# Adding the last term of a mixture-of-experts block by accumulating transfers on GpSimd's queue instead of on VectorE

## What was changed

While the experts still run, after its last load of expert input, SyncE now stores seven of the eight parts of `x_sb` to the output. For those seven passes VectorE's last addition goes away: GpSimd issues a transfer that adds the gated sum in `y_got` onto the output in DRAM. The eighth pass is as it was: VectorE adds, SyncE stores.

```diff
+                BY_DMA = tuple(range(NPASS - 1))
...
                 def _(sp):
...
                         on_groups(sp, step)
+                        for i in BY_DMA:
+                            sp.dma_start(out_v[:, i * HC:(i + 1) * HC, :], x_pass(i)).then_inc(sem("rows_out"), 16)
                         for par in range(2):
                             sp.wait_ge(sem(f"y_stored{par}"), NG // 2 * 16 * GS)
                         for i in range(NPASS):
                             sp.dma_start(y_got[0][i][:], y_v[:, 0, i * HC:(i + 1) * HC, :]).then_inc(sem(f"y_loaded{i}"), 16)
-                        for i in range(NPASS):
-                            sp.wait_ge(sem("out_ready"), i + 1)
-                            sp.dma_start(out_v[:, i * HC:(i + 1) * HC, :], x_pass(i)).then_inc(sem("out_stored"), 16)
-                        sp.wait_ge(sem("out_stored"), 16 * NPASS)
+                        sp.wait_ge(sem("out_ready"), 1)
+                        sp.dma_start(out_v[:, (NPASS - 1) * HC:, :], x_pass(NPASS - 1)).then_inc(sem("out_stored"), 16)
+                        sp.wait_ge(sem("out_stored"), 16)
...
                         on_groups(pool, lambda g, j, w, e: scatter(g, j % 2))
+                        pool.wait_ge(sem("rows_out"), 16 * len(BY_DMA))
+                        for i in BY_DMA:
+                            pool.wait_ge(sem("combine_step"), steps_before(i + 1))
+                            pool.dma_start(out_v[:, i * HC:(i + 1) * HC, :], y_got[0][i][:], accum_op=ALU.add).then_inc(sem("rows_added"), 16)
+                        pool.wait_ge(sem("rows_added"), 16 * len(BY_DMA))
...
                             dve.wait_ge(sem("combine_step"), steps_before(i + 1))
-                            dve.tensor_tensor(x_pass(i), x_pass(i), y0, ALU.add).then_inc(sem("out_ready"), 1)
+                            if i not in BY_DMA:
+                                dve.tensor_tensor(x_pass(i), x_pass(i), y0, ALU.add).then_inc(sem("out_ready"), 1)
```

## The computation

```python
    h = jax.nn.gelu(jnp.einsum('ecd,edh->ech', disp, w1) + b1[:, None, :], approximate=False)
    y = jnp.einsum('ech,ehd->ecd', h, w2) + b2[:, None, :]
    yk = y[e_flat, p_flat]
    w = gvals.reshape(-1).astype(x.dtype)
    out = (yk * w[:, None]).reshape(N, K, D).sum(axis=1)      # N = 4096 tokens, K = 2, D = 128
...
    x = x + ga * attention(h)
    h = _layernorm(x, axis=-1) * (1 + cb) + sb
    x = x + gb * ffn(h)
```

## Baseline

| what | before |
|---|---|
| time, median of 3 runs | 739.9 us (739.82 to 741.62) |
| the profiled execution's own time | 739.03 us |
| its span | 737.3 us |
| PE busy | 708.7 us (96%) |
| DVE busy | 547.6 us (74%) |
| ACT busy | 384.2 us (52%) |
| POOL busy | 336.5 us (46%) |
| mean granted TensorE clock | 0.993 |

### Its profile

One profiled execution on the slowest core, in us unless ns is written; L12 is line 12 of the kernel. 1 busy time (PEld: TensorE's weight loads), 2 busy tenths in 40 slices (PEclk: granted clock), 3 DMA queues, 4 the chain that ended last, 5 costly groups with the idle time before them and its releaser, 6 DMA issues. The chain is left out here.

```text
span 737.3 us, 27606 instructions
## 1 busy us (share of the span) xinstructions
PE 708.7 (96%) x11581; PEld 613.6 (83%) x11581; DVE 547.6 (74%) x1684; ACT 384.2 (52%) x740; POOL 336.5 (46%) x630
## 2 busy tenths in 40 slices
PE   7999999999999999999999999999998789999996
PEld 6778888888888888888888888878887779999994
DVE  6587888888888888888888878878875355665417
ACT  4655665666555566556665556655652135444310
POOL 3002445455554444545555544445446405555550
PEclk9999999999999999999999999999999999999998
DMA  9983000000000000000000000000000144554128
GB/s 248 366 309 119 10 10 10 10 10 11 10 14 14 10 10 10 11 9 11 9 11 10 16 12 10 11 10 10 10 10 14 40 156 150 156 165 126 54 86 296
DMA packets 32707, 47.27 MB, mean 64 GB/s; under 512 B 4132, under 2 KB 20168, under 8 KB 32584
## 3 DMA queue, kind: packets, MB, share of 16 engines
q1 hardware_dynamic: 23296, 32.62, 13.2%
q0 software_dynamic: 4096, 8.42, 3.5%
q10 hardware_dynamic: 5192, 4.47, 1.9%
HBM read 22.21 MB, written 23.36 MB: 62 GB/s over the span
## 5 line engine op out<-in xcount | busy, mean ns | idle before, releaser
L1264 POOL DMA_INDIRECT y_rows<-y_sb,row_id x64 | 62.7, 980 | 65.6 <-DVE y_sb L1408 49.6
L638 ACT COPY v_sb<-bank 128x512 f32<-128x512 f32 x64 | 37.6, 587 | 98.3 <-PE bank L279 94.9
L1008 POOL TENSOR_TENSOR h_lo<-h_full,h_hi 128x192 fp32r<-128x192 f32 x32 | 19.1, 598 | 130.8 <-ACT h_hi L631 130.8
L1078 POOL DMA_INDIRECT dispatched<-h_cur,slot x64 | 67.1, 1049 | 18.1 <-issue 16.1
L1342 ACT ACTIVATE hidden<-bank,b_col 128x512 f32<-128x512 f32 x64 | 43.2, 688 | 58.2 <-PE bank L1315 57.8
L515 PE MATMUL bank<-woT,attT 128*128 128x128 f32 x512 | 64.9, 280 | 0.4 <-ACT attT L724 0.4
L753 DVE SCALAR_TENSOR_TENSOR expo_q<-norm_q,bank 128x512 f32<-128x512 f32 x64 | 43.9, 688 | 27.4 <-PE bank L279 27.1
L622 ACT ACTIVATE phi_k<-expo_k 128x1024 f32<-128x1024 f32 x32 | 33.9, 1058 | 58.0 <-DVE expo_k L753 58.0
L1284 PE MATMUL bank<-w_sb,hidden 128*128 128x128 f32 x512 | 59.7, 275 | 0.8 <-issue 0.8
L515 PEld LDWEIGHTS bank<-woT,attT 128*128 128x128 f32 x512 | 59.7, 192 | 0.7 <-ACT attT L724 0.6
L1284 PEld LDWEIGHTS bank<-w_sb,hidden 128*128 128x128 f32 x512 | 58.3, 192 | 1.2 <-issue 1.2
(11 more groups left out here) (236 smaller groups left out, 2074.6 us busy)
## 6 DMA issues: line engine op xcount, KB each, us to landing
dispatched<-blank SPq DMA_DIRECT2D x16, 524.0 KB, 2.8
region<-dispatched SPq DMA_DIRECT2D x30, 262.0 KB, 3.0
y_rows<-blank SPq DMA_DIRECT2D x8, 512.0 KB, 4.4
w_nat<-in_L_ffn_w_dram SPq DMA_DIRECT2D x8, 256.0 KB, 3.4
y_got<-y_rows SPq DMA_DIRECT2D x8, 256.0 KB, 6.9
y_got<-y_rows ACTq DMA_DIRECT2D x8, 256.0 KB, 7.5
out_dram<-x_sb SPq DMA_DIRECT2D x8, 256.0 KB, 3.0
w_sb<-in_L_ffn_w_dram ACTq DMA_DIRECT2D x6, 256.0 KB
```

Source lines behind the costliest of these rows:

```text
L1078: pool.indirect_dma_start(out=dispatched[:, :], in_=h2_cur[par][:], in_offset=None, out_offset=bass.IndirectOffsetOnAxis(ap=slot[par][:, k ...
L1264: pool.indirect_dma_start(out=y_rows[:, :], out_offset=bass.IndirectOffsetOnAxis(ap=row_id[par][:, t:t + 1].bitcast(U32), axis=0), in_=y_s ...
```

## Timing with the edit

About level: a run takes 0.43% more time than it did.

| | before | changed |
|---|---|---|
| median of 35 runs each | 739.38 us (737.62 to 742.55) | 743.06 us (739.65 to 745.08) |
| ratio to before, 95% interval | 1 | 1.0043 (1.0033 to 1.0053) |
| the profiled execution's own time | 739.03 us | 742.4 us |
| its span | 737.3 us | 740.7 us |
| first load of `y_rows` issued | 714.99 us | 715.10 us |

The kernel is slower by 0.43%, some 3.2 us (the two medians differ by 3.7 us). In the two profiled executions everything up to the loads of `y_rows` takes the same time within 0.1 us; the difference of 3.3 us lies in the tail.

A forecast was written before the change was run, and what follows sets the result against it. The DMA engines were taken to bound the tail: 25.3 us of work packed from 716 us ends at 741.3 us, 4 us later; 3 of these on 739.9 gave 743.0 us, between 737.0 and 752.0.

The forecast's parts named there:

- VectorE's seven additions of 0.69 us gone: In the tail: 4.8 us off VectorE lets the end follow the last load, at 735.1 us, gaining about 2 us.
- competition with the loads: In the tail: accumulations compete with loads still coming in; no size was given.
- Its other side: In the tail: accumulations cost DMA no more than plain stores, the last load's path holds, about 737.5 us; chance of faster 0.2.
- The doubling: On the DMA engines: an accumulation takes twice a 0.95 us store, 1.9 us, so seven take 13.3 us instead of 6.7.
- The packed sum: DMA work from 716 us on: 18.7 us grows to 25.3 us, packed without a gap, ending at 741.3 us, 4 us later.
- 3 of its 4 us: At the end: only 3 of the 4 us loss counted, as the doubling may be too high; 739.9 plus 3.
- The early stores of x: Before the tail: these stores lie under the experts and should cost nothing.
- GpSimd's preparation: In the tail: GpSimd prepares each accumulation at roughly 1 us, as it does a scatter, which doesn't bind.

## Looking back

### Why the prediction was right

The forecast was slower, 743.0 us within 737.0 to 752.0 us, with a chance of 0.56 for slower, because accumulating transfers would load the DMA engines more than plain stores. Measured were 743.06 us, against 739.38 us in the same comparison, a ratio of 1.0043 (1.0033 to 1.0053). The mechanism was right. Two things were not: what GpSimd's queue does to the loads was given no price, and the closeness of the time is partly luck.

**Main cause.** An accumulating transfer moves its bytes at about half the rate of a plain store. With the loads done, accumulations alone moved 180 GB/s (176 to 181 in the run that held them back until the loads had landed); plain stores of the same parts in the same 512-byte pieces moved 346 GB/s. The seven accumulations carry 1.84 MB, 10.2 us at their rate, so they are still in work when all compute engines have finished: the last instruction of VectorE ends at 733.25 us, the span at 740.7 us. Turning the seven into plain stores on the same GpSimd queue, with the rest of the change kept (so x is missing from those parts), took the tail (from the first load of the expert rows to the end) from 25.6 to 22.4 us.

**The bill.** The change's tail is 3.3 us longer than before (25.6 less 22.3), a gain and a larger loss, from one profiled execution of each kernel:

- VectorE's seven additions of 0.69 us gone: with those passes stored plainly from SyncE's queue the tail was 20.0 us, a gain of 2.3 us (its ratio was 0.9982, 0.9961 to 1.0003). The forecast had said some 2 us, an end 20.1 us after the loads' issue, since the last load, not VectorE, then sets the end. That step held; only half of the 4.8 us taken off VectorE counted.
- From there to the change it is 5.6 us (25.6 less 20.0) for the addition and the queue together. By the rates the addition alone explains 4.9 us: 1.84 MB take 10.2 us at 180 GB/s and 5.3 us at 346.
- With plain stores on GpSimd's queue in between, the same 5.6 us split as 2.4 us for the queue (22.4 less 20.0) and 3.2 us for the addition (25.6 less 22.4). That split isn't the change's: the plain stores on that queue are recorded in packets of 3.2 KB in mean and held up the last loads to 16.1 us after their issue, the accumulations, in packets of 0.5 KB, only to 14.6 us, from 13.7 us before. With the plain stores the late loads set the end and the DMA engines stood idle from 736 to 738 us, just before it; in the change the accumulations left over set it.

The forecast only named competition with the loads, without a price. Its other side (an accumulation as cheap as a plain store gives about 737.5 us) rested on this being nothing, and it isn't: plain stores on GpSimd's queue gave 740.74 us against 740.2 us before, a ratio of 1.0007 (0.9984 to 1.0029), no gain to be seen. On SyncE's queue the median was 737.52 us.

**The doubling.** The forecast took an accumulation as twice a plain store of 0.95 us, 1.9 us of the DMA engines' time, and feared that to be somewhat too high. By packet records it was 2.1 us, by rates 346 against 180 GB/s a factor of 1.9: the factor was right. In time by the rates both are shorter, 0.76 and 1.46 us, so the seven cost 4.9 us more, not 6.6 us. The Trainium skill (Collectives: The Full Stack, The bandwidth ceiling: the fold count and why AG ≠ RS ≠ AR) says of the reduce step of a ring collective that its addition needs two source reads on one ring, which about halves the rate against a copy, by a measured 1.93. The factor here is of that size; that the same two reads cause it, no run here shows. The profile's own byte counts don't show a read of the target, as HBM read is 22.21 MB in both kernels:

```profile
HBM read 22.21 MB, written 25.20 MB: 64 GB/s over the span
```

**The packed sum.** The forecast added 18.7 us of DMA work and the surplus to 25.3 us, packed from 716 us on without a gap: an end at 741.3 us. The span ended at 740.7 us, with the engines' share at 1.0 or above from 718 to 738 us. That the engines bound the tail is confirmed; that sum and end agree is partly luck. The packet records sum to 113.0% of 24.7 us, 27.9 us and not 25.3, and only because they overlap does the work fit into 24.7 us. The forecast then took 3 of its 4 us by feel and set them on 739.9 us: the loss was 3.7 us by the medians, and the kernel before ran at 739.38 us, so an error of 0.7 us and one of 0.5 us nearly cancel in the time of 743.0 us.

**What does not bind.** The early stores of x were taken to be free. Added alone to the kernel before they left its tail at 22.3 us (ratio 0.9994, 0.9967 to 1.0020). GpSimd's preparation was put at 1 us each and measured 1.28 us; its last issue ended at 733.1 us, and the engines went on at the same 180 GB/s until 736 us and were done only shortly before 740.7 us, so it wasn't the limit.

**Other explanations tried.** Pieces of 2 KB instead of 512 bytes on the DRAM side: 200 GB/s instead of 180, tail 25.4 us, so the piece is not the main price. Accumulations held until the loads had landed: tail 30.0 us, so the loss isn't contention that separation would cure. Three accumulations instead of seven: 22.6 us; VectorE's last addition ended 19.5 us after the loads' issue, as before, its saving turned into a wait for TensorE, whose first pass sum starts behind 158 dummy transposes at the same moment in both. Partly open stays why GpSimd's plain stores delay the loads: with accumulations on the same queue the last loads came after 14.6 us in pieces of 512 bytes and after 17.9 us in pieces of 2 KB, which speaks for the size, but no run gave plain stores on GpSimd's queue smaller packets.

### What to carry to other kernels

Before moving an addition from an engine into a transfer, look at what bounds the stretch where the transfer runs. Here the DMA engines were near full while VectorE had 4.8 us to give, of which only 2.3 us lay on the path; a transfer with the addition took about the DMA time of two plain stores, and ran on GpSimd's queue, where even plain stores, in larger packets, left no gain to be seen. An accumulating transfer didn't pay in the last microseconds of a load-and-store tail. That it would pay where the DMA engines are idle is likely, but wasn't tried. And look at what the freed engine waits for next: here it was first a sum that stands behind dummy work of fixed length.

### What the runs showed of the hardware

- Accumulations into DRAM alone ran at 180 GB/s in pieces of 512 bytes and at about 200 GB/s in pieces of 2 KB; plain stores in pieces of 512 bytes at 346 GB/s. Pieces four times as large brought about a tenth.
- GpSimd was busy 1.28 us for an accumulating transfer of 512 pieces of 512 bytes, 0.87 us for one in 2 KB pieces, and 0.75 us for the plain transfer of the same part. Seven accumulating transfers issued back to back took it 9.3 us, with 1.4 to 4.6 us recorded for each.
- Plain stores on GpSimd's queue delayed other queues' loads by 2.5 us (16.1 against 13.6 us after their issue) more than the same stores on SyncE's queue did. Accumulations on GpSimd's queue delayed them by 0.9 us in pieces of 512 bytes and by 4.2 us in pieces of 2 KB (14.6 and 17.9 against 13.7 us in the kernel before).
- An accumulation's read of its target is in none of the profile's byte counts, while the DMA share rises to 1.45 at 180 GB/s (1.12 at 204 GB/s in pieces of 2 KB, 1.15 at 346 GB/s for plain stores): a low rate at full share is how to see it.
